# Projection groups cut into parts, dealt evenly over the attention steps and set between the next scores and the products with V

## What was changed

Parts, a new place, an even deal, bias columns first.

Each group except the transposes is cut into four parts of two matmuls. `_spread` now deals the parts of all four chunks evenly over pairs of steps (the first pair of a pair of heads gets 1.0, 1.5, 2.0 and 2.0 times as much, in place of a hand-made list in the first chunk and 2.5, 3.0 and 8.0 in the others). On TensorE a pair of steps now has: the scores of the next two steps, the parts, then the products with V. The ring of exponentials has four places instead of three; for their room the row `cAr` and the sums `ssum` share one place. In the feed-forward list T2 and F of one token tile stand further apart. A value group is taken out of PSUM by ScalarE right behind its last part, no longer one step later. The loads of the key and query bias columns go from behind the first bias-table transfer to the front of the queue; the normalization of tiles 4 and 5 goes from ahead of the steps into them.

```diff
-COST = {"T1": 0.7, "K": 1.74, "Q": 1.74, "V": 1.74, "O": 1.74, "F": 1.74, "T2": 0.7, "MG": 2.0, "WB": 1.74}
+COST = {"T1": 0.6, "T2": 0.6}
+PARTS = 4
+def _parts(seq):
+    out = []
+    for item in seq:
+        if item[0] in COST:
+            out.append((item, COST[item[0]]))
+        elif item[0] in PSUM_KINDS:
+            out += [(("part", item, i), 0.435) for i in range(PARTS)]
+        else:
+            out.append((item, 0.0))
+    return out
+def _spread(seq, qc, first_weight):
+    slots = [s for s, step in enumerate(STEPS) if step[0] == qc and s % 2 == 0]
     weight = [first_weight if STEPS[s][2] == 0 else 1.0 for s in slots]
+    todo = _parts(seq)
+    total = sum(cost for _, cost in todo)
     out = {s: [] for s in slots}
     done, upto = 0.0, 0.0
+    for s, wt in zip(slots, weight):
         upto += wt * total / sum(weight)
+        while todo and done < upto - 0.5 * todo[0][1]:
+            item, cost = todo[0]
+            if item[0] == "part" and item[1][0] == "O" and s - slots[0] <= MULTIPLY[qc]:
+                break
+            done += cost
+            out[s].append(todo.pop(0)[0])
+    out[slots[-1]] += [item for item, _ in todo]
...
-    before += [("K", 0, 0), ("Q", 0, 0), ("L1", 4), ("L1", 5)] + [("V", t, 0) for t in range(4)]
-    before += [("Z1", 4), ("Z1", 5)]
+    before += [("K", 0, 0), ("Q", 0, 0)] + [("V", t, 0) for t in range(4)]
+    seq = [k0[1], q0[1], ("L1", 4), ("L1", 5), ("Z1", 4), ("Z1", 5), k0[2], q0[2], v[1]] + _project(2)
...
-    for s, (qc, d, kt) in enumerate(STEPS):
+    for s in range(0, len(STEPS), 2):
+        order += [("EX", s), ("EM", s)]
...
+        order += [("EX", s + 1), ("EM", s + 1)]
+        order += [("QK", i) for i in (s + 2, s + 3) if i < len(STEPS)]
+        order += late + later.pop(s, []) + later.pop(s + 1, []) + blocks + loads
...
             order.append(item)
-            if item[0] == "V" or item[0] == "T1" and item[2] == 1:
-                late.append(item)
+            if item[0] == "part" and item[2] == PARTS - 1:
+                put_out(item[1])
+                if item[1][0] in "KQ" and item[1][1] > 0:
+                    blocks.append(("LD", *item[1]))
             elif item[0] in PSUM_KINDS:
                 put_out(item)
-        if s % 2:
-            order += [("QK", i) for i in (s + 1, s + 2) if i < len(STEPS)] + [("PV", s - 1), ("PV", s)]
+        order += [("PV", s), ("PV", s + 1)]
...
-        sP, _ = sb("sP", [128, 3, 2, 512], BF16)
+        sP, _ = sb("sP", [128, 4, 2, 512], BF16)
...
-                if s >= 3:
-                    e.wait_ge(t_pv, s - 2)
+                if s >= 4:
+                    e.wait_ge(t_pv, s - 3)
...
         def sync(e):
             e.dma_start(out=sccol[:], in_=ccol_d[:]).then_inc(l_ccol, 16)
+            e.dma_start(out=sbkc[:], in_=bkc_d[:]).then_inc(l_bkc, 16)
+            e.dma_start(out=sbqc[:], in_=bqc_d[:]).then_inc(l_bqc, 16)
...
             spread_table(0, slice(0, 4))
-            e.dma_start(out=sbkc[:], in_=bkc_d[:]).then_inc(l_bkc, 16)
-            e.dma_start(out=sbqc[:], in_=bqc_d[:]).then_inc(l_bqc, 16)
             e.wait_ge(t_m1, 6)
             load_x(4)
```

More of the change, by code:

```diff
@@ L54, in _feed_forward @@
     b = [list(x) for x in between]
[L55 to L62, removed]
+    return [("O", t, 0), ("O", t, 1), *b[0], ("O", t + 1, 0), ("Z2", t), ("O", t + 1, 1), ("H2", t),
+            ("O", t + 2, 0), ("Z2", t + 1), ("QZ", t), ("O", t + 2, 1), ("H2", t + 1), ("B", t), *b[1],
+            ("T2", t), ("QZ", t + 1), ("Z2", t + 2), *b[2], ("H2", t + 2), ("B", t + 1),
+            ("T2", t + 1), ("F", t, 0), ("F", t, 1), ("QZ", t + 2), ("T2", t + 2), ("B", t + 2),
+            ("F", t + 1, 0), ("F", t + 1, 1), *b[3], ("O", t + 3, 0), ("O", t + 3, 1),
+            ("F", t + 2, 0), ("Z2", t + 3), ("F", t + 2, 1), ("H2", t + 3), *b[4], ("QZ", t + 3), *b[5],
+            ("T2", t + 3), ("B", t + 3), *b[6], ("F", t + 3, 0), ("F", t + 3, 1)]
 def _last_feed_forward(t):
@@ L84, in _values @@
     return [("V", t, 0), ("V", t, 1)]
-COST = {"T1": 0.7, "K": 1.74, "Q": 1.74, "V": 1.74, "O": 1.74, "F": 1.74, "T2": 0.7, "MG": 2.0, "WB": 1.74}
-def _spread(seq, slots, first_weight):
-    hold = MULTIPLY[STEPS[slots[0]][0]]
+COST = {"T1": 0.6, "T2": 0.6}
[12 more added lines that the diff above has]
+    slots = [s for s, step in enumerate(STEPS) if step[0] == qc and s % 2 == 0]
     weight = [first_weight if STEPS[s][2] == 0 else 1.0 for s in slots]
-    total = sum(COST.get(i[0], 0.0) for i in seq)
+    todo = _parts(seq)
+    total = sum(cost for _, cost in todo)
     out = {s: [] for s in slots}
-    todo = list(seq)
     done, upto = 0.0, 0.0
-    for i, (s, wt) in enumerate(zip(slots, weight)):
+    for s, wt in zip(slots, weight):
         upto += wt * total / sum(weight)
[L101 to L104, removed]
+        while todo and done < upto - 0.5 * todo[0][1]:
[5 more added lines that the diff above has]
+    out[slots[-1]] += [item for item, _ in todo]
     return out
@@ L129, in _make_plan @@
-    k2 = [("K", 2, d) for d in range(NP)]
-    q2 = [("Q", 2, d) for d in range(NP)]
-    wof = [("WOF", c) for c in range(NCH)]
[L132 to L145, removed]
@@ L146, in _make_plan @@
-    fill |= _spread(seq, slots[3], 8.0)
+    before += [("K", 0, 0), ("Q", 0, 0)] + [("V", t, 0) for t in range(4)]
+    k0, q0, k1, q1, k2, q2, k3, q3 = ([(which, qc, d) for d in range(NP)] for qc in range(NQC) for which in "KQ")
+    v = [("V", t, half) for t in range(NT) for half in (0, 1)]
+    mg = [("MG", g) for g in range(8)]
+    seq = [k0[1], q0[1], ("L1", 4), ("L1", 5), ("Z1", 4), ("Z1", 5), k0[2], q0[2], v[1]] + _project(2)
+    seq += [k0[3], q0[3], v[3]] + _project(3) + [v[5], k0[4], q0[4], mg[0], v[7], k1[0], q1[0], k0[5], q0[5]]
@@ new lines, in _make_plan @@
+    seq += [k1[1], q1[1], mg[1], k1[2], q1[2], k0[6], q0[6], v[8], v[9], k1[3], q1[3], mg[2], k0[7], q0[7], v[10]]
+    seq += [k1[4], q1[4], v[11], mg[3], v[12], k1[5], q1[5], v[13], k1[6], q1[6], v[14], mg[4], k1[7], q1[7], v[15]]
+    fill = _spread(seq, 0, 1.0)
+    wof = [("WOF", c) for c in range(NCH)]
+    seq = _project(4) + [("PK", 4), v[16], v[17], ("PK", 5), mg[5], wof[0], v[18], wof[1], v[19], ("PK", 6)]
+    seq += _project(5) + [wof[2], ("PK", 7), v[20], mg[6], wof[3], v[21], ("BO",), wof[4], v[22], wof[5], v[23],
+                          mg[7], wof[6], k2[0], wof[7], k2[1], ("PK", 0), k2[2], ("PK", 1)]
@@ new lines, in _make_plan @@
+    seq += [("WB", 0), ("PK", 2), ("WB", 1), ("FB",), ("X2", 0), ("X2", 1), ("X2", 2), k2[3], ("PK", 3), ("ON",)]
+    seq += _feed_forward(0, [[k2[4]], [k2[5]], [k2[6]], [k2[7]], q2[0:2], q2[2:4], q2[4:5]]) + q2[5:]
+    fill |= _spread(seq, 1, 1.5)
+    seq = _project(6) + v[24:26] + _project(7) + v[26:32] + k3[:1]
+    seq += _feed_forward(1, [[], [k3[1]], [k3[2]], [k3[3]], [q3[0]], [q3[1]], [q3[2]]])
+    fill |= _spread(seq, 2, 2.0)
+    seq = [q3[3], k3[4], q3[4], k3[5], q3[5]] + _feed_forward(2, [[k3[6]], [q3[6]], [q3[7]], [k3[7]], [], [], []])
@@ L147, in _make_plan @@
+    fill |= _spread(seq, 3, 2.0)
     after = _last_feed_forward(12)
@@ L172, in put_out @@
                 loads.append(("X2", NT - 1))
-    held = []
     for item in BEFORE:
         order.append(item)
-        if item[0] == "T1":
-            held.append(item)
-        elif item[0] == "M1" and item[1] % 4 == 3:
+        if item[0] == "M1" and item[1] % 4 == 3:
             order.append(("out", item))
-        elif item[0] in PSUM_KINDS:
+        elif item[0] in PSUM_KINDS and item[0] != "T1":
             put_out(item)
@@ L185, in _make_order @@
             order.append(("LM",))
+        if item == ("T1", 1, 1):
+            put_out(("T1", 0, 0))
+            put_out(("T1", 1, 0))
         if item == ("M1", 7):
-            for t1 in sorted(held, key=lambda i: i[2]):
-                put_out(t1)
+            put_out(("T1", 0, 1))
+            put_out(("T1", 1, 1))
     late = []
@@ L191, in _make_order @@
     order += [("QK", 0), ("QK", 1)]
-    for s, (qc, d, kt) in enumerate(STEPS):
[L194 to L209, removed]
+    for s in range(0, len(STEPS), 2):
+        qc, _, kt = STEPS[s]
+        order += [("EX", s), ("EM", s)]
+        if kt == 0 and s:
+            order += [("SU", s - 1), ("NM", s - 1)]
+            later.setdefault(s + INVERT[qc], []).append(("NR", s - 1))
+            later.setdefault(s + INVERT[qc] + 2, []).append(("NB", s - 1))
+            later.setdefault(s + MULTIPLY[qc], []).append(("NX", s - 1))
+        order += [("EX", s + 1), ("EM", s + 1)]
+        order += [("QK", i) for i in (s + 2, s + 3) if i < len(STEPS)]
+        order += late + later.pop(s, []) + later.pop(s + 1, []) + blocks + loads
+        late.clear()
         blocks.clear()
@@ L216, in _make_order @@
             order.append(item)
-            if item[0] in "KQ" and item[1] > 0:
-                blocks.append(("LD", *item))
-            if item[0] == "V" or item[0] == "T1" and item[2] == 1:
-                late.append(item)
```

(162 more changed lines are left out.)

## The computation

```python
mod = (silu(c) @ wmod).reshape(8, 6, 1, -1)
sa, ca, ga, sb, cb, gb = (mod[:, i] for i in range(6))      # ga, gb kept away from 0
h = layernorm(x) * (1 + ca) + sa
q, k, v = h @ Wq.T + bq, h @ Wk.T + bk, h @ Wv.T + bv       # 16 heads of 64
sim = q @ k.T + rel_emb[bucket] * 64**-0.5                  # causal: -inf above the diagonal
x = x + ga * (softmax(sim) @ v @ Wo.T + bo)
h = layernorm(x) * (1 + cb) + sb
act = 127 / max(|h|)                                        # per token
hq = clip(round(h * act), -128, 127) / act
x = x + gb * (hq @ ternary(packed).T * scale + bias)
```

## Where the time went without the edit

| | us |
|---|---|
| time, median of 3 | 792.27 (788.77 to 828.47) |
| profiled execution, its own time | 791.28 |
| its span, slowest core (cores: 780.6 to 789.7) | 789.7 |
| TensorE (PE) busy | 626.7 (79%) |
| ScalarE (ACT) busy | 398.3 (50%) |
| VectorE (DVE) busy | 381.7 (48%) |
| ScalarE's idle time ahead of exponentials, ended by scores | 208.8 |

### One profiled run, no edit

How to read it: one execution, slowest core, us unless ns; L and a number is a source line. 1 busy time by engine, 2 the same in 40 slices (tenths; PEclk the granted TensorE clock), 3 DMA queues, 4 the chain that set the end, 5 groups by cost and what they waited for, 6 DMA issues and landing times.

```text
span 789.7 us, 11792 instructions; the slowest of 8 cores (780.6 to 789.7 us)
## 1 busy us (share of the span) xinstructions
PE 626.7 (79%) x3073; PEld 273.5 (35%) x3073; DVE 381.7 (48%) x760; ACT 398.3 (50%) x468; POOL 93.1 (12%) x192
## 2 busy tenths in 40 slices
PE   2973479889779797598789988899788788767965
PEld 2951234444333232233333332333233233222322
DVE  2121434654675487456522455556224553332486
ACT  1210352323566245254587665566767888666142
POOL 4500211111223102010100110000000000000020
PEclk9997789999888999699999998999999999898987
DMA  8999658655577651144402311315100012010102
GB/s 256 309 169 245 129 156 183 172 168 143 139 200 242 116 130 22 56 76 114 100 8 24 47 33 35 106 33 122 36 8 3 8 61 88 7 36 32 54 26 81
DMA packets 39580, 78.45 MB, mean 99 GB/s; under 512 B 14527, under 2 KB 20575, under 8 KB 38112
## 3 DMA queue, kind: packets, MB, share of 16 engines
q0 software_dynamic: 13056, 39.87, 23.7%
q1 hardware_dynamic: 26464, 37.84, 16.3%
HBM read 82.22 MB, written 10.02 MB: 117 GB/s over the span
## 4 chain that ended last, share of the span: by engine, by line
PE 54%; ACT 13%; DVE 11%; issue 10%; DMA 7%; SPq 4%; POOL 0%; DVEq 0%; ACTq 0%; POOLq 0%
PE p_o L637 13%; ACT sP L1058 9%; PE p_f L564 8%; PE p_s L616 8%; PE p_f L575 7%; PE p_f L695 6%; PE p_f L651 5%; DMA sx_first<-x 3%; SPq L1241 3%; DMA wma<-wma 2%; PE p_f L587 2%; DVE sam L961 2%; ACT ssum L1071 1%; PE p_o L543 1%; DMA sden<-ssum 1%
## 5 line engine op out<-in xcount | busy, mean ns | idle before, releaser
L1058 ACT ACTIVATE sP<-p_s 128x1024 bf16<-128x1024 f32 (+1 forms) x320 | 275.0, 895 | 233.2 <-PE p_s L616 208.8
L637 PE MATMUL p_o<-sP,sV 128*65 128x512 bf16 (+3 forms) x640 | 153.3, 363 | 10.4 <-DVE sP L896 5.1
L616 PE MATMUL p_s<-sQ,sK 64*128 64x512 bf16 (+3 forms) x640 | 102.6, 364 | 48.9 <-ACT sP L1058 35.5
L896 DVE TENSOR_TENSOR sP<-sP,sE 128x480 bf16<-128x480 bf16 (+2 forms) x152 | 52.6, 360 | 115.8 <-ACT sP L1058 114.5
L564 PE MATMUL p_f<-hT,wqk_s 128*128 128x512 bf16 x368 | 86.5, 382 | 4.8 <-DVE sK L792 4.3
L637 PEld LDWEIGHTS p_o<-sP,sV 128*65 128x65 bf16 x640 | 58.5, 113 | 90.2 <-issue 66.2
L575 PE MATMUL p_f<-wv_s,hT 128*128 128x512 bf16 x240 | 64.1, 419 | 16.0 <-ACT hT L1091 13.3
L616 PEld LDWEIGHTS p_s<-sQ,sK 64*128 64x128 bf16 x640 | 26.8, 94 | 133.1 <-issue 131.8
L695 PE MATMUL p_f<-wf_s,qT 128*128 128x512 bf16 x208 | 56.5, 421 | 16.7 <-DVE qT L986 16.7
L651 PE MATMUL p_f<-wo_s,sQ 128*128 128x512 bf16 x213 | 52.1, 389 | 0.0
L564 PEld LDWEIGHTS p_f<-hT,wqk_s 128*128 128x128 bf16 x368 | 35.1, 98 | 47.9 <-issue 9.7
(11 more groups left out here) (127 smaller groups left out, 621.1 us busy)
## 6 DMA issues: line engine op xcount, KB each, us to landing
wmb<-wmb POOLq DMA_DIRECT2D x32, 512.0 KB, 8.7
wqk_s<-wqk POOLq DMA_DIRECT2D x40, 256.0 KB, 5.3
wma<-wma POOLq DMA_DIRECT2D x8, 1024.0 KB, 22.7
x<-x SPq DMA_DIRECT2D x15, 512.0 KB, 3.6
out<-x SPq DMA_DIRECT2D x15, 512.0 KB, 2.6
sx<-x SPq DMA_DIRECT2D x11, 512.0 KB, 5.5
wst<-wo SPq DMA_DIRECT2D x8, 512.0 KB, 8.4
srb<-drec SPq DMA_DIRECT2D x31, 128.0 KB
```

What stands on the lines that cost most here:

```text
L616: m = e.matmul(p_s[s % 2][:, 512 * hb + qoff:512 * (hb + 1)], sK[o:o + 64, kt // 4, d, 128 * (kt % 4):128 * (kt % 4 + 1)], sQ[qc % 2][o:o ...
L637: m = e.matmul(p_o[0:65, 512 * hb + qoff:512 * (hb + 1)], sV[:, kt, 2 * d + hb, :], sP[:, s % 3, hb, qoff:512], start=(kt == 0), stop=(kt ...
L896: e.tensor_mul(sP[:, s % 3, :, lo:lo + width], sP[:, s % 3, :, lo:lo + width], sE[:, 2 * d:2 * d + 2, skip:skip + width]).then_inc(v_p, 1)
L1058: e.activation(sP[:, s % 3, :, qoff:512], p_s[s % 2][:].rearrange("p (h j) -> p h j", h=2)[:, :, qoff:512], AF.Exp, bias=EXPB, scale=F1).t ...
```

## Expected

TensorE was taken to bound the kernel from 140 to 740 us (busy 501.4 of 600). Order (20 to 25 plus 15), clock 10 and start 8, less 8 for value groups, made about 48 us: 792 to 744 us, range 716 to 778.

## Measured

Run time went up by 5.8%.

The change made the kernel slower: 838.12 us (median of 4, 837.38 to 842.86) beside 793.05 us for the kernel before in the same comparison, a ratio of 1.0576 with a 95% interval of 1.0526 to 1.0627. One of the four runs of the kernel before (828.47 us) was in the chip's slower state, which the ratios leave out and the medians hold. The profiled execution took 837.81 us; its slowest core spans 836.2 us, and the cores agree (823.8 to 836.2).

The account below looks back on a forecast made before the run.

Parts of the forecast that it names:

- parts run while ScalarE works, and so fill TensorE's waits: From 140 to 740 us, groups dealt as parts fall into TensorE's waits: 20 to 25 us late, 15 us in two earlier stretches.
- 20 to 25 us had been claimed for the last 240 us: In the last 240 us, parts instead of whole groups fall into TensorE's waits at step pairs, saving 20 to 25 us.
- the wider spacing of the transposes T2 and the ternary product F shortens their chain: In the two stretches before the last 240 us, spacing shortens VectorE and ScalarE chains only in part; within 15 us there.
- fewer long gaps give back 10 us by the clock: About an eighth of the 140 to 740 us stretch runs at TensorE's lower clock; fewer long gaps return some 10 us.
- the start gives 8 us: At the start, the bias-column wait (11.8 us) and the first exponential's wait behind normalization of tiles 4 and 5 move: 8 us.
- value groups emptied by ScalarE ahead of its next exponentials cost 8 us: Value groups ending inside the parts must be emptied before ScalarE's next exponentials, stopping scores about a microsecond; 8 us taken off.
- The way to the other side: ScalarE's in-order evictions and normalizations stop scores in most pairs of the first three chunks; about 805 us; slower given 0.07.

## Review

### Why the prediction was wrong

The prediction was 744 us (716 to 778), faster with a chance of 0.81. The kernel took 838.12 us beside 793.05.

The main cause: at the first steps of a pair of heads ScalarE copies the row of sums out of PSUM between its two exponentials (1.02 us, after the last product with V). The old order gave TensorE groups to do ahead of the scores, and most of them at just these steps. The new order puts the second score first; it waits for the second exponential, which waits for the copy, and all parts wait with it. TensorE's waits there rose from 6.9 to 67.9 us, and with nothing but the copy moved behind both exponentials the kernel took 798.46 us: 39.7 of the 45.1 us lost. With the copy left where it was and only the parts put back ahead of the scores it took 786.11 us, 52.0 less, so the net loss comes from the new place. The trace of the kernel before already held the wait: where no group stood ahead of the scores, the second score waited 1.70 us behind this copy.

The second cause is a transfer. The new deal moved the query group that triggers 2 MB of loads from about 114 to 126 us, right ahead of the third transfer of sums. It landed after 25.1 us; VectorE, in order, waited 18.8 us and TensorE 17.6. With only these loads issued near 104 us the kernel took 831.64 us, 6.5 less; with the copy moved as well it took 786.94, 11.5 below the moved copy alone. Part of the wait stayed (the sums still took 17.8 us to land), while GpSimd's weight loads held the DMA engines for 79.8% of that stretch.

Point by point:

- That parts run while ScalarE works, and so fill TensorE's waits, for 35 to 40 us, is the step that failed. It took every wait of TensorE for an exponential as a place that parts would fill. But parts behind the second score cannot fill a wait that this score itself has; only work ahead of it can. These waits went from 35.5 to 91.9 us. With the parts put back ahead of the scores, still cut and evenly dealt, they were 17.0 us. What the change gains comes from the rest of it and not from the place: with the parts put back and the 2 MB of loads issued early the kernel took 774.73 us, and the third chunk of queries 148.8 us where it had taken 167.7. Which of the cutting, the deal and the new feed-forward order earns this was not separated. The fourth chunk went only from 154.9 to 151.2, where 20 to 25 us had been claimed for the last 240 us, most of which it fills.
- That the wider spacing of the transposes T2 and the ternary product F shortens their chain fits the trace: TensorE's wait for `qT` ahead of F on VectorE fell from 16.7 to 2.8 us. The spacing was not tried by itself.
- That fewer long gaps give back 10 us by the clock was wrong in sign. Long gaps grew, and the granted clock from 140 to 300 us fell from 0.94 to 0.82; TensorE's busy time for the same work rose from 626.7 to 638.9 us. With only the copy moved it was 620.7, so part of what the copy cost was paid as slower matmuls.
- That the start gives 8 us looks right in size (the third copy of the sums starts at 131.6 us, before at 140.0) but is in part luck. The 11.8 us wait for the bias columns went, and another took its place: VectorE stood 27.6 us for the bias table, and TensorE 16.3 us behind that. And 429 matmuls were done by that copy where 441 had been. From there to the end of the first chunk, with the same number of matmuls to within one, the changed kernel took 104.5 us, before 69.5; with the copy moved and the loads early it still took 78.4. So the start's gain did not last in any kernel, and why these last 9 us stay is open.
- That value groups emptied by ScalarE ahead of its next exponentials cost 8 us named the right engine and a real cost: with these evictions moved behind the next exponentials, on top of the moved copy and the early loads, the kernel went from 786.94 to 775.27 us, 11.7 us (0.9911 and 0.9728 of the kernel before, in two comparisons). The way to the other side (ScalarE's in-order evictions and normalizations, 805 us) was thus seen on the right engine, but at the wrong item; the copy of the sums was not in the sum at all.

What stays open is how far the repairs add: the parts ahead of the scores and late evictions were not tried together, and the wait for the bias table at the start was not tried by itself. With the copy moved, the loads early and the evictions late the new place reached 775.27 us, the old place with early loads alone 774.73; no run shows a gain from the new place.

### What to carry to other kernels

Before an instruction is moved ahead of filler work, look for the slowest release that its wait can have, not the usual one: here it was the second exponential at the change of a pair of heads, with a copy in front of it on an in-order engine, 31 times in the kernel. Filler helps only ahead of the instruction that waits. When a deal of work is evened out, follow what the moved items trigger as well: a load issued 12 us later landed in front of a 4 KB transfer that three engines were waiting for.

### What the runs showed of the hardware

In this case a 4 KB transfer was not short when the DMA engines were busy: the sums landed in 1.9 us (kernel before, 300 to 340 us), in 17.8 us beside another queue's loads, which held the DMA engines for 79.8% of the stretch, and in 25.1 us with 2 MB issued just ahead of it on its own queue and GpSimd's loads beside. The copy of one row out of PSUM, on one partition, took 1.02 us, as long as an exponential over 128 partitions of the same 1024 columns. One wait of 17.6 us cost TensorE more than itself: the group that followed it started with four matmuls in 1.86 us, where four take 1.04 us in undisturbed stretches.
